# A two-layer graph network with two expert mixtures: table preparation and beta additions split over several readings of node numbers, dense windows computed ahead, and ScalarE's copies of one group placed between the normalisings of the next

## The chip, the cores and the metric

The kernel runs on one core of a Trainium2 chip. Its engines work side by side, each with its own list of instructions: TensorE (matmul, PE in the rows; PEld is its weight load), VectorE (DVE), ScalarE (ACT), GpSimd (POOL) and SyncE (SP, here a queue of DMA orders). They wait for each other by semaphores. The metric is device microseconds (us) of the core, and a kernel's time is the median of several runs. Three runs of the kernel before were timed: 2623.54, 2625.29 and 2627.82 us, the median 2625.29.

## The reference

There are 3125 nodes with 256 features and 103125 edges, the loops included, sorted by destination. Four residual blocks follow each other, each on the layer-normalised nodes:

```python
x = x + gat(_layernorm(x), src, dst, W, attn_l, attn_r)      # edge attention, 8 heads of 32, elu
x = x + moe0(_layernorm(x), ...)   # 6 experts, top 2, three layers of 256: relu, relu, linear
x = x + sage(_layernorm(x), ...)   # relu(x @ W_self + mean(x[src] over dst) @ W_neigh + b)
x = x + moe1(_layernorm(x), ...)   # 16 experts, top 2, 256 -> 512 -> 256, then
                                   # layernorm(x + moe) * gamma + beta
```

For the mean over neighbours the kernel needs, for each edge, the number of its source and of its destination. The sources are split into a tile of 128 nodes and a row in it, the destinations into windows of 10.

## The kernel before, in words

Nodes stand in 25 tiles of 128 rows; five tiles make a group, so there are five groups. The stages run one after the other: an opening, the edge attention over 51 batches of edges (the first 1400 us), the routing and the experts of the first mixture (names that begin with x_), the blend (s_), the neighbour sums, called dense (g_), the routing and experts of the second mixture (y_), and the last combination. Each engine's list is in the order in which the program writes it; nothing reorders it later.

**Mixtures (`run_experts`).** Tokens were scattered by expert into a table in DRAM, and a tile here is 256 tokens of one expert: 28 tiles in the first mixture, 34 in the second. The steps of a tile are: SyncE fetches its rows (`x_xr`), TensorE turns them (L1581, four transpositions), ScalarE copies them out (`take`), TensorE and ScalarE run the hidden layers, TensorE the output layer, VectorE adds the output bias (`add_bias`, L1655), and GpSimd scatters the result. Buffers are double. `across` writes these steps out as a pipeline: each step of a tile stands one tile behind the step ahead of it, first in a written-out head, then in a loop of two tiles per body, then in a written-out end. On VectorE the first step is `read_ids` (L1643): it takes the node numbers out of a turned tile's rows. Only after that reading does SyncE fetch the rows of the tile two further on into the same buffer:

```python
            def next_rows(t):
                frm = first_row(t.at(ES))
                sp.wait_ge(ids_ready, t.count())
                sp.dma_start(xr[t.u][:], frm).then_inc(rows_in[t.u], 16)
```

SyncE's queue is in order too: behind the fetch of a tile's rows stand the weights of its three layers (L1095), each ordered when the matmuls of the tile two back have left the buffer.

After the third reading VectorE does a piece of other work, `meanwhile`. In the first mixture that is `prepare_groups`, the tables that the dense stage needs (the least node of each chunk, a division of the source numbers into tile and row, the number of rounds, slots); in the second it is `add_beta`, five additions of beta to the residual x, which first wait for beta and gamma. Then VectorE waits for the mixture's biases (`e_consts`).

**Blend.** For each group VectorE adds the experts' outputs and takes mean and variance, GpSimd computes the scales (L1914), ScalarE normalises the five tiles (L2004) and casts the group to bf16 (L2008, `cast_first`), VectorE subtracts to get what the cast left (`first_rest`), ScalarE casts that (L2012, `cast_second`), and VectorE subtracts again. For each of the five tiles TensorE turns it (L1979), ScalarE copies it (L2018, `take`), TensorE multiplies it with W_self, after a short product for the bias (L1988), and ScalarE copies the sum into `own` (L2022, `keep`). ScalarE's order in a group is: five normalisings, first cast, second cast of the group before, five pairs of copies.

**Dense.** There are 34 batches of 24 chunks of 128 edges. For each, VectorE copies two columns into `now` (L1002, L1003), compares them with a table to get one-hot matrices (L1010, L1011), TensorE counts edges per source and cell and multiplies the counts with the three bf16 parts of the nodes (L915), and the sums are folded by destination (L925) and added by VectorE into `accT` (L1023). The batches run once per round (`rounds2`), which is one round for this input; `by_rank` writes a head, a loop and an end of three batches. Each round begins with `set_windows` (L971 to L984), which computes each edge's cell and each batch's slot and base for the current turn, and ends with `next_turn`.

## Time and profile before

| | |
|---|---|
| median of three runs | 2625.29 us |
| the profiled execution's own time | 2623.8 us |
| its span in the trace | 2621.9 us |
| TensorE busy, matmul (PE) / weight load (PEld) | 1977.2 us, 75% / 1425.1 us, 54% |
| VectorE busy (DVE) | 1409.8 us, 54% |
| ScalarE busy (ACT) | 449.2 us, 17% |
| GpSimd busy (POOL) | 1054.9 us, 40% |
| TensorE's mean granted clock, share of full | 0.799 |

The busy shares are means over stages of very different kinds, so the stage has to be read before a share says anything. The profile's matmul records are pipelined and can lie over each other, so a sum of a group's records can be larger than the time it took. A row of the order of time begins with its start and its length; the bracket at its end says how long the engine was idle before it, and what ended that.

### The profile page before, as it was taken

To read this page: it belongs to the slowest core of one execution; us is meant where nothing else is said; L and a number is where in the kernel's file an instruction comes from. 1 tells how busy PE (TensorE), PEld (TensorE's weight loads), DVE (VectorE), ACT (ScalarE), POOL (GpSimd) and SP (SyncE) were. 2 spreads that over 40 slices of the span, in tenths; PEclk is the share of its full clock that TensorE was granted. 3 is DMA by queue.
4 is the path that set the end of the run, shared out by engine and by line. 5 is a ranking of instruction groups with operands and counts; after the bars stand their busy time and mean duration, and the time that the engine had idled before them with its cause. 6 is when DMAs were issued, how large, how long until landed. Compare 5 with 4: busy or idle time off the path is not lost. (4 is left out here: it accounts for less than half of the span.)

```text
span 2621.9 us, 34282 instructions
## 1 busy us (share of the span) xinstructions
PE 1977.2 (75%) x8967; PEld 1425.1 (54%) x8967; DVE 1409.8 (54%) x4310; ACT 449.2 (17%) x1027; POOL 1054.9 (40%) x1088
## 2 busy tenths in 40 slices
PE   5457788887877887888835399469999997199980
PEld 4134444444444444444423288339999986188870
DVE  6445555555555555555656411559888857221117
ACT  2000000000000000000012134243333320032221
POOL 1666666666666666666206133200000003522221
PEclk9677777777777777777865699679999997599995
DMA  6444444444444444444222277429900002266654
GB/s 197 108 109 123 123 113 124 123 121 113 125 123 120 115 123 123 120 114 125 68 73 90 83 232 234 140 51 233 229 21 0 0 8 64 98 200 216 213 159 149
DMA packets 255966, 321.41 MB, mean 123 GB/s; under 512 B 64440, under 2 KB 207522, under 8 KB 255767
## 3 DMA queue, kind: packets, MB, share of 16 engines
q1 hardware_dynamic: 198464, 174.84, 24.6%
q0 software_dynamic: 50208, 138.59, 19.3%
q10 hardware_dynamic: 7238, 7.39, 1.0%
q14 instruction: 40, 0.33, 0.0%
q8 instruction: 16, 0.26, 0.0%
HBM read 217.43 MB, written 103.68 MB: 122 GB/s over the span
## 5 line engine op out<-in xcount | busy, mean ns | idle before, releaser
L517 POOL DMA_INDIRECT f_buf<-ftab,scol x806 | 789.0, 979 | 449.4 <-issue 244.2
L630 PE MATMUL ps<-f_buf,f_hot_e 128*128 128x265 f32 x1632 | 382.5, 391 | 10.7 <-issue 7.6
L630 PEld LDWEIGHTS ps<-f_buf,f_hot_e 128*128 128x128 f32 x1632 | 320.6, 197 | 82.2 <-issue 18.8
L915 PE MATMUL ps<-nb_parts,g_counts 128*120 128x256 bf16 x2550 | 306.7, 273 | 0.0
L915 PEld LDWEIGHTS ps<-nb_parts,g_counts 128*120 128x120 bf16 x2550 | 283.6, 133 | 1.9
L609 PE MATMUL ps<-f_diag,f_ones 128*128 128x512 f32 x204 | 182.1, 1046 | 92.8 <-issue 59.4
L784 DVE TENSOR_TENSOR f_buf<-f_buf,ps 128x1024 f32<-128x1024 f32 x204 | 235.4, 1217 | 17.7 <-issue 16.7
L1011 DVE TENSOR_SCALAR g_cell_hot<-nb_table,g_now 128x250 bf16<-128x250 int16 x816 | 230.0, 282 | 0.0
L1010 DVE TENSOR_SCALAR g_src_hot<-nb_table,g_now 128x128 bf16<-128x128 int16 x816 | 201.9, 247 | 28.6 <-PE ps L906 28.3
L600 PE MATMUL ps<-ident,f_left 128*128 128x512 f32 x204 | 189.4, 1084 | 20.6 <-ACT f_left L659 20.4
L1188 POOL MEMSET y_r_half<- 128x25 f32 x1 | 0.1, 122 | 435.4 <-POOLq L868 435.4
L793 DVE TENSOR_TENSOR f_st<-f_st,ps 128x265 f32<-128x265 f32 x51 | 22.0, 432 | 281.7 <-PE ps L636 281.7
L636 PE MATMUL ps<-f_part,f_place 128*128 128x265 f32 x102 | 54.4, 630 | 154.1 <-ACT f_part L674 154.1
L947 ACT CAST g_counts<-ps 128x500 bf16<-128x500 f32 x204 | 115.0, 580 | 228.7 <-PE ps L906 225.6
L1563 POOL DMA_INDIRECT ys<-y_y,y_to x68 | 65.4, 962 | 205.6 <-DVE y_y L1655 195.3
L609 PEld LDWEIGHTS ps<-f_diag,f_ones 128*128 128x128 f32 x204 | 55.0, 296 | 169.1 <-issue 125.8
L745 DVE TENSOR_REDUCE ps<-ps 128x8 f32<-128x1024 f32 x51 | 62.8, 1232 | 139.5 <-issue 115.6
L906 PE MATMUL ps<-g_cell_hot,g_src_hot 128*128 128x250 bf16 x816 | 120.0, 276 | 13.0 <-DVE g_cell_hot L1011 13.0
L1594 PE MATMUL ps<-y_eT,y_wts 128*128 128x256 f32 x544 | 124.0, 381 | 0.0
L1606 PE MATMUL ps<-y_wts,y_h 128*128 128x256 f32 x544 | 122.8, 379 | 0.0
L636 PEld LDWEIGHTS ps<-f_part,f_place 128*128 128x128 f32 x102 | 20.6, 251 | 176.7 <-ACT f_part L674 176.7
L1655 DVE TENSOR_TENSOR y_y<-ps,y_obias 128x256 f32<-128x256 f32 x68 | 25.7, 420 | 166.8 <-PE ps L1606 166.8
(457 smaller groups left out, 2787.4 us busy)
## 6 DMA issues: line engine op xcount, KB each, us to landing
y_wts<-in_L_ffn_w_dram SPq DMA_DIRECT2D x68, 512.0 KB, 4.1
xs<-zero_rows SPq DMA_DIRECT2D x33, 1032.0 KB, 16.7
x_wts<-in_L_ffn_expert_w_dram SPq DMA_DIRECT2D x84, 256.0 KB
xs<-zero_rows SPq DMA_DIRECT2D x51, 403.1 KB
f_buf<-ftab,scol POOLq DMA_INDIRECT x806
y_xr<-xs SPq DMA_DIRECT2D x34, 258.0 KB
x_xr<-xs SPq DMA_DIRECT2D x28, 258.0 KB
f_st<-state SPq DMA_DIRECT2D x51, 132.5 KB
```

Of the source, the lines that this page charges most:

```text
L517: nc.gpsimd.indirect_dma_start(out=buf[u][:, j, :], out_offset=None, in_=s.ftab, in_offset=bass.IndirectOffsetOnAxis(ap=s.scol[:, b * CB + ...
L600: nc.tensor.matmul(wide[:, w:w + 4, :], left[b.side][:].rearrange("p j h -> p (j h)"), bc(s.ident[:], 1, 4), start=True, stop=False)
L609: nc.tensor.matmul(wide2[:, h:h + 4, :], ones[:], diag[b.side][:, h:h + 4].rearrange("p h j w -> p h (j w)"), start=True, stop=False)
L630: last = nc.tensor.matmul(acc, hot_e[b.side][:, j, :], buf[b.slot][:, j, :], start=j == 0, stop=j == CB - 1)
L784: nc.vector.tensor_tensor(m, m, bc(ex[:, j:j + QJ, :], 3, HD), ALU.mult).then_inc(msg_ready, 1)
L906: last = nc.tensor.matmul(cells[b.bank(k)][:, j // GC, :], src_hot[:, at, 0:TP], cell_hot[:, at, :], start=j % GC == 0, stop=j % GC == GC - 1)
L915: last = nc.tensor.matmul(acc[b.side], counts[b.side][:, t, :], s.parts[:, t, n, :], start=t == 0 and n == 0, stop=t == NT - 1 and n == PA ...
L947: nc.scalar.copy(o, cells[b.bank(k)].rearrange("p g (t w) -> p g t w", w=W10)).then_inc(laid, 1)
L1010: nc.vector.tensor_scalar(src_hot[:, at, :], s.table[:, 0:128], now[b.side][:, 0, at:at + 1], None, ALU.is_equal)
L1011: last = nc.vector.tensor_scalar(cell_hot[:, at, :], s.table[:], now[b.side][:, 1, at:at + 1], None, ALU.is_equal)
L1594: last = nc.tensor.matmul(hid[k][t.u][:, f, :], wts[t.u][:, at + (c * n + f) * 128:at + (c * n + f + 1) * 128], frm[:, c, :], start=c == 0 ...
L1606: last = nc.tensor.matmul(out_ps[t.u][:, z, :], h[L - 1][t.u][:, c, z * 128:(z + 1) * 128], wts[t.u][:, at + c * D:at + (c + 1) * D], star ...
```

## The change

Four things are changed; the lists of TensorE, GpSimd and SyncE stay as they were.

- First mixture: `prepare_groups` is cut into six parts, and part n stands behind the n-th reading. So that six readings can be told apart, `across` writes out two bodies of the loop on VectorE (`peeled=2`). The last two parts also compute what the dense stage needs for its first turn: base, slot and cell, which become tiles that outlive the stages. The wait for the biases stands at the start of VectorE's list.
- Dense: `set_windows` at the start of a round is gone. The cells of a next turn are computed in the written-out end of a round, in the step after the last batch, and its slots and bases behind it.
- Second mixture: the five additions of beta stand one each behind the first five readings, the wait for beta and gamma behind the first.
- Blend: on ScalarE, one normalising of a group alternates with the copies of one tile of the group before.

```diff
@@ stage_dense, VectorE
-            def set_windows():
...
+            def set_cells():
                 by_chunk = lambda x: x[:].rearrange("p (g j) -> p g j", j=GC)
                 nc.vector.tensor_scalar(fc[:], s.gmin[:], turn_at[:], None, ALU.add)
+                dve.drain()
+                nc.vector.tensor_tensor(by_chunk(t1), s.dcol[:, 0:NC].rearrange("p (g j) -> p g j", j=GC), bc(fc[:], 2, GC), ALU.subtract)
+                dve.drain()
+                number_cells(nc, dve, s, t1[:])
...
             with dve.Fori(0, rounds2(dve)) as q:
-                set_windows()
-
                 def step(b, on):
...
+                    if isinstance(b.i, int) and b.i == NDB:
+                        next_turn()
+                        set_cells()
 
                 by_rank(dve, q, 3, step)
-                next_turn()
+                set_slots()
@@ run_experts, VectorE
-                if isinstance(t.b, int) and t.n == ES:
-                    meanwhile(dve)
-                    dve.wait_ge(e_consts, n_consts)
+                if isinstance(t.b, int) and t.n < len(meanwhile):
+                    meanwhile[t.n](dve)
...
+            dve.wait_ge(e_consts, n_consts)
             nc.vector.tensor_scalar(places[:], s.iota[:, 0:TM * TH], 128.0, s.part[:, 0:1], ALU.mult, ALU.add)
-            across(dve, bodies(dve), [read_ids] + [skip] * L + [add_bias, skip])
+            across(dve, bodies(dve), [read_ids] + [skip] * L + [add_bias, skip], peeled=2)
@@ beta_parts
+            if b == 0:
+                dve.wait_ge(gb_in, 32)
+            x = s.x[:, b * BT:(b + 1) * BT, :]
+            nc.vector.tensor_tensor(x, x, bc(s.beta[:], 1, BT), ALU.add)
...
@@ table_parts
+        on.tensor_scalar(s.base[:], s.bmin2[0:1, :], float(N), None, ALU.min)
+        dve.drain()
+        on.tensor_tensor(s.slot[:], s.slot0[:], s.bmin2[:], ALU.subtract)
+
+    def first_cells(dve):
+        on.tensor_tensor(by_chunk(t1), s.dcol[:, 0:NC].rearrange("p (g j) -> p g j", j=GC), bc(s.gmin[:], 2, GC), ALU.subtract)
+        dve.drain()
+        number_cells(nc, dve, s, t1)
+
+    return [first_nodes, source_tiles, source_rows, count_rounds, first_slots, first_cells]
@@ blend, ScalarE
-            for b in range(NB):
...
-                normalise(b)
-                cast_first(b)
-                if b:
-                    cast_second(b - 1)
-                in_turn(BT, [lambda j: take(b * BT + j), follow])
+            for b in range(NB + 1):
+                for j in range(BT):
+                    if b < NB:
+                        normalise(b, j)
+                    if b:
+                        take((b - 1) * BT + j)
+                        if j:
+                            keep((b - 1) * BT + j - 1)
+                    if b == NB and j == 1:
+                        cast_second(NB - 1)
+                if b < NB:
+                    cast_first(b)
+                if b:
+                    keep(b * BT - 1)
+                    if b < NB:
+                        cast_second(b - 1)
```

Three places in the lists of instructions follow, each before and after. On VectorE at the start of the first mixture, before: three readings of `x_ids`, then the tables (`nb_table`, `nb_gmin`, `x_gmax` and `nb_bmin` are tables and least or largest node numbers; `accT` is scratch here).

```order
L1643 SCALAR_TENSOR_TENSOR x_ids<-x_xr,x_serves 128x2 x3
L1829 CAST nb_table<-x_cells 128x250
L1830 CAST accT<-scol 128x816
L1831 TENSOR_REDUCE nb_gmin<-cmin 128x408
L1832 TENSOR_REDUCE x_gmax<-cmax 128x408
L1833 TENSOR_REDUCE nb_bmin<-cmin 128x34
L1835 TENSOR_TENSOR x_gmax<-x_gmax,nb_gmin 128x408
L1836 TENSOR_TENSOR x_reach<-nb_gmin,nb_bmin 128x408
L1838 SCALAR_TENSOR_TENSOR x_reach<-nb_gmin,x_reach 128x408
```

The same place after, from the end of the first part to the third reading; L131 to L145 are the division of the source numbers (`nb_qcol`).

```order
L1835 TENSOR_REDUCE nb_bmin<-cmin 128x34
L1642 SCALAR_TENSOR_TENSOR x_ids<-x_xr,x_serves 128x2
L131 TENSOR_SCALAR nb_qcol<-accT 128x816
L133 CAST x_whole<-nb_qcol 128x816
L135 CAST nb_qcol<-x_whole 128x816
L137 SCALAR_TENSOR_TENSOR accT<-nb_qcol,accT 128x816
L139 TENSOR_TENSOR nb_qcol<-nb_qcol,accT 128x816
L141 TENSOR_SCALAR accT<-nb_qcol 128x816
L143 TENSOR_TENSOR accT<-accT 128x816
L145 TENSOR_TENSOR nb_qcol<-nb_qcol,accT 128x816
L1642 SCALAR_TENSOR_TENSOR x_ids<-x_xr,x_serves 128x2
```

The second reading stands behind the first part of the tables, the third behind the division; the subtractions of L1835 and L1836 before stand behind the third reading now.

On VectorE at the start of the dense stage, before: the load of the number of rounds, then the windows (`g_fc` to `g_cell`), then the first copies into `g_now`.

```order
L886 TENSOR_LOAD nb_rounds
L886 ISA x2
L1028 UNCONDITIONAL_BRANCH
L971 TENSOR_SCALAR g_fc<-nb_gmin,g_turn_at 128x408
L972 TENSOR_SCALAR g_bfirst<-nb_bmin,g_lap_at 128x34
L973 TENSOR_SCALAR g_slot<-nb_slot,g_turn_at 128x34
L975 TENSOR_SCALAR g_base<-g_bfirst 1x34
L976 TENSOR_TENSOR g_slot<-g_slot,g_bfirst 128x34
L977 TENSOR_TENSOR g_t<-dcol,g_fc 128x816
L979 TENSOR_SCALAR g_cell<-g_t 128x816
L981 SCALAR_TENSOR_TENSOR g_cell<-g_t,g_cell 128x816
L982 TENSOR_TENSOR g_t<-g_t,nb_qcol 128x816
```

The same place after.

```order
L885 TENSOR_LOAD nb_rounds
L885 ISA x2
L1026 UNCONDITIONAL_BRANCH
L1000 COPY g_now<-nb_rcol 128x24
L1001 COPY g_now<-nb_cell 128x24
L1005 ISA
L1008 TENSOR_SCALAR g_src_hot<-nb_table,g_now 128x128
L1009 TENSOR_SCALAR g_cell_hot<-nb_table,g_now 128x250
```

The ten instructions of the windows are gone from here; the first copies come straight behind the branch, and take the cells from the persistent `nb_cell`.

On ScalarE in the blend, before, from the end of one group to the fourth sum of the next (`s_h0` and `s_h1` are the two buffers of normalised nodes, `s_hT0` and `s_hT1` those of turned tiles, `ps` the matrix engine's sums).

```order
L2022 COPY own<-ps 128x256 x2
L2004 ACTIVATE s_h1<-x,s_shift,s_rstd 128x256 x5
L2008 CAST nb_parts<-s_h1 128x5x256
L2012 CAST nb_parts<-s_rest0 128x5x256
L2018 COPY s_hT1<-ps 128x256
L2018 COPY s_hT0<-ps 128x256
L2022 COPY own<-ps 128x256
L2018 COPY s_hT1<-ps 128x256
L2022 COPY own<-ps 128x256
L2018 COPY s_hT0<-ps 128x256
L2022 COPY own<-ps 128x256
```

The same place after, from the end of one pass into the next.

```order
L2052 COPY s_hT0<-ps 128x256
L2056 COPY own<-ps 128x256
L2042 CAST nb_parts<-s_h1 128x5x256
L2056 COPY own<-ps 128x256
L2046 CAST nb_parts<-s_rest0 128x5x256
L2038 ACTIVATE s_h0<-x,s_shift,s_rstd 128x256
L2052 COPY s_hT1<-ps 128x256
L2038 ACTIVATE s_h0<-x,s_shift,s_rstd 128x256
L2052 COPY s_hT0<-ps 128x256
L2056 COPY own<-ps 128x256
L2038 ACTIVATE s_h0<-x,s_shift,s_rstd 128x256
L2052 COPY s_hT1<-ps 128x256
```

The five normalisings that stood together stand one by one between the copies of the group before, and the first cast stands ahead of the last copy of that group's sums.

## Rows read from the trace of the kernel before

**Rows 1.** Stretches by stage: PE, PEld, DVE, ACT, POOL busy, clock, DMA share, GB/s.

```profile
1475.00:1655.00 180.00, 163.54 (x784) 142.35 (x784) 50.86 (x167) 63.23 (x140) 52.89 (x55) 0.95 0.64 193
1663.00:1754.00 91.00, 53.91 (x175) 33.48 (x175) 49.40 (x126) 41.27 (x85) 12.46 (x11) 0.71 0.22 75
1754.00:2158.00 404.00, 388.50 (x3502) 375.27 (x3502) 333.38 (x1787) 127.76 (x239) 0.00 (x0) 0.97 0.40 87
...
2291.00:2545.00 254.00, 249.02 (x1212) 219.01 (x1213) 41.64 (x139) 73.20 (x170) 61.55 (x64) 0.98 0.65 202
```

**Rows 2.** Order of time on VectorE, first mixture: start, length, instruction, idle before.

```profile
1476.50 0.22 DVE L1643 SCALAR_TENSOR_TENSOR x_ids<-x_xr,x_serves 128x2 f32<-128x2 f32 x1 [4.88 <-PE ps L1581]
...
1481.65 0.29 DVE L1829 CAST nb_table<-x_cells 128x250 int16<-128x250 int32 x1
...
1485.23 0.58 DVE L1835 TENSOR_TENSOR x_gmax<-x_gmax,nb_gmin 128x408 f32<-128x408 f32 x1
...
1487.38 0.57 DVE L131 TENSOR_SCALAR nb_qcol<-accT 128x816 f32<-128x816 f32 x1
...
1494.35 1.01 DVE L1841 SCALAR_TENSOR_TENSOR nb_rcol<-nb_qcol,accT 128x816 f32<-128x816 f32 x1
...
1496.43 0.15 DVE L131 TENSOR_SCALAR x_turns<-x_most 128x1 f32<-128x1 f32 x1
...
1501.45 0.15 DVE L131 TENSOR_SCALAR x_gcol<-part 128x1 f32<-128x1 f32 x1
...
1505.13 0.22 DVE L1643 SCALAR_TENSOR_TENSOR x_ids<-x_xr,x_serves 128x2 f32<-128x2 f32 x1
```

**Rows 3.** Order of time on TensorE, first mixture: the turning of tiles.

```profile
1484.77 0.60 PE L1581 MATMUL ps<-ident,x_xr 128*128 128x128 f32 x4
...
1490.39 0.60 PE L1581 MATMUL ps<-ident,x_xr 128*128 128x128 f32 x4
...
1508.09 1.12 PE L1581 MATMUL ps<-ident,x_xr 128*128 128x128 f32 x4 [11.92 <-DMA x_xr<-xs]
...
1517.46 0.60 PE L1581 MATMUL ps<-ident,x_xr 128*128 128x128 f32 x4
```

**Rows 4.** Order of time on SyncE's queue, first mixture, behind the fetch of rows.

```profile
1506.65 2.64 SPq L1095 DMA_DIRECT2D x_wts<-in_L_ffn_expert_w_dram  x3
```

**Rows 5.** The page's DMA issues: count, KB each, median us from issue to landing.

```profile
y_wts<-in_L_ffn_w_dram SPq DMA_DIRECT2D x68, 512.0 KB, 4.1
```

**Rows 6.** Order of time in the blend: ScalarE, TensorE and GpSimd.

```profile
1677.45 2.57 ACT L2004 ACTIVATE s_h<-x,s_shift,s_rstd 128x256 f32<-128x256 f32 x5 [28.33 <-POOL s_shift L1914]
...
1683.88 0.63 PE L1979 MATMUL ps<-ident,s_h 128*128 128x128 f32 x2
...
1686.04 0.29 POOL L1914 TENSOR_TENSOR s_shift<-s_nmean,s_rstd 128x5 f32<-128x5 f32 x1
...
1686.63 0.64 PE L1979 MATMUL ps<-ident,s_h 128*128 128x128 f32 x2
...
1692.09 0.37 ACT L2022 COPY own<-ps 128x256 f32<-128x256 f32 x1 [0.90 <-PE ps L1990]
...
1695.00 1.26 ACT L2008 CAST nb_parts<-s_h 128x1280 bf16<-128x1280 f32 x1
...
1697.74 0.39 PE L1988 MATMUL ps<-s_brows,s_ones 3*128 3x256 bf16 x1 [3.80 <-ACT s_hT L2018]
...
1702.60 0.38 PE L1979 MATMUL ps<-ident,s_h 128*128 128x128 f32 x2
...
1704.09 0.38 PE L1979 MATMUL ps<-ident,s_h 128*128 128x128 f32 x2
...
1753.72 0.37 ACT L2022 COPY own<-ps 128x256 f32<-128x256 f32 x1 [0.90 <-PE ps L1990]
```

**Rows 7.** Order of time on VectorE: the start of the dense stage, and an addition in its end.

```profile
1755.38 0.43 DVE L971 TENSOR_SCALAR g_fc<-nb_gmin,g_turn_at 128x408 f32<-128x408 f32 x1 [0.86 <-issue]
...
1761.21 0.18 DVE L1002 COPY g_now<-nb_rcol 128x24 f32<-128x24 f32 x1
...
2149.66 0.42 DVE L1023 TENSOR_TENSOR accT<-accT,ps 128x256 f32 x1 [9.32 <-PE ps L925]
```

More of the change, by code:

```diff
@@ L1695, in tail_bodies, with across @@
     return -(-(n_steps - 1) // ES)
-def across(eng, bodies, steps):
+def across(eng, bodies, steps, peeled=0):
     ahead = len(steps) - 1
     end = tail_bodies(len(steps)) * ES
-    for turn in range(ahead):
-        for lag, step in enumerate(steps[:turn + 1]):
-            step(Tile(0, turn - lag))
-    with eng.Fori(0, bodies) as b:
+    for n in range(ahead + peeled * ES):
+        for lag, step in enumerate(steps):
+            if n >= lag:
+                step(Tile(0, n - lag))
+    with eng.Fori(peeled, bodies) as b:
         for u in range(ES):
@@ L1810, in _, with table_parts @@
             finish(NB - 1)
[L1813 removed]
+def table_parts(nc, s, sb, cells, numbered):
+    on = nc.vector
     whole = sb("whole", [128, NC], I32)
@@ new lines, in count_rounds @@
+    def count_rounds(dve):
+        floor_div(on, dve, turns[:], most[:], W10, u2[:], u1[:])
+        on.tensor_reduce(most[:], reach[:], AX_X, ALU.max)
+        dve.drain()
+        on.tensor_scalar(most[:], most[:], float(W10 - 1), None, ALU.add)
+        dve.drain()
+        floor_div(on, dve, laps[:], most[:], W128, u2[:], u1[:])
+        on.tensor_scalar(turns[:], turns[:], 1.0, None, ALU.add)
+        on.tensor_scalar(laps[:], laps[:], 1.0, None, ALU.add)
+        dve.drain()
+        on.tensor_scalar(s.lim2[:], turns[:], float(W10), None, ALU.mult)
+        on.tensor_tensor(s.rounds2[:], turns[:], laps[:], ALU.mult)
+        dve.drain()
@@ L1837, in prepare_groups @@
     dve.drain()
[L1838 to L1841 removed]
+    nc.vector.tensor_tensor(s.cell[:], s.cell[:], t1, ALU.mult)
     dve.drain()
[L1843 removed]
```

126 lines of the change are left out of this document (57 added, 69 removed).

## The prediction

> **What bounds the kernel now.** I read the busy time of each engine by stage first [rows 1], then the order of time in the two places where TensorE rests. The edge stage of layer 0 fills the first half of the span and is not touched. In the first mixture TensorE is busy 163.5 of 180 us, in the neighbour sums ("dense", 1754 to 2158) 388.5 of 404, in the second mixture 249.0 of 254: it is the bound of all three, and only a gap of its own can be won back there. In the blend (1663 to 1754) nobody is full: 53.9 of 91 us on TensorE, 49.4 on VectorE, 41.3 on ScalarE, so it is a chain of hand-overs.
>
> The gap in the first mixture is one: TensorE turns tiles at 1484.77 and 1490.39, 5.62 us apart, then rests 11.92 us for the rows of the next tile (1508.09) and takes 9.37 us to the one after (1517.46) [rows 3]. VectorE shows why. It reads the node numbers of the first tiles, then runs 23.5 us of table instructions from 1481.65 on, and reads those of the fourth tile only at 1505.13 [rows 2]; the fetch of rows waits for that reading. At the pace of 5.62 the turning at 1517.46 would have come at 1490.39 + 11.24 = 1501.6, so the block costs 15.8 us, of which 9.37 - 5.62 = 3.75 us are the slower matmuls after the rest.
>
> **First mixture: tables in six parts.** Nothing is saved in instructions; the parts stand behind the first six readings. Their lengths from the starts in rows 2: first part 1481.65 to 1485.23, 3.58 us; second (the division) 1487.38 to 1494.35, 6.97; third 1485.23 to 1487.38 and 1494.35 to 1496.43, 4.23; fourth to 1501.45, 5.02; fifth to 1505.13, 3.68; new beside the old are base, slot and the cells, which the dense stage computes today in 5.83 us with three additions that fall away [rows 7], so about 5.4. Sum 28.9 us. With six readings (0.22 each) and three additions of a bias (about 1.4 each, an estimate from the reading-to-reading steps) VectorE has 34.4 us of work for six tiles of 5.62 = 33.7: it is just over TensorE's pace while the parts last, and level again a tile or two later.
>
> Step by step: the first reading ends at 1476.72 [rows 2], the first part at 1480.3, the second reading at 1480.5, the second part at 1487.5, the third reading at 1487.7. From the end of a reading to the turning of its rows it takes 1505.35 to 1508.09, 2.74 us [rows 2, 3], so the fifth tile can be turned at 1490.4: on time. Behind that reading SyncE's queue holds the next weights, some 1.1 us per order (three in 2.64 us plus the first's start) [rows 4], so tile 3's first layer is ordered at 1489.0. Its landing is not in the trace; a tile's rows of like size need at most 2.74, the second mixture's weights, twice as large, 4.1 [rows 5]. So they are there at 1491.6 to 1493.1 where TensorE wants them at 1490.8: a stall of 0.8 to 2.3 us, I take 2. The fourth reading comes at 1492.3 instead of 1505.13, and each later fetch is 3 us or more ahead of need. I add 1.3 us for VectorE's 0.7 over pace and one more late order. Gain 15.8 - 3.3 = 12.5 us; best 15.0 (stall 0.8 only), least 15.8 - 2.3 - 0.8 - 3.75 = 8.9 us, if the small stalls bring the slow clock back for one stretch as the long one does now. The biases that VectorE now waits for at the start were waited for by ScalarE at the start already, so that wait ends nothing later.
>
> **Dense stage.** At its start VectorE computes windows from 1755.38 to 1761.21 before the first copy into `now`, while TensorE has nothing [rows 7]. With them done, the stage begins 5.83 us earlier, and as TensorE is busy for 388.5 of 404 us after it [rows 1], all of it reaches the end. The next turn and its cells, executed though there is one turn, now stand in the tail: some 5.4 us and the short turn arithmetic, under 7 us in all, between two additions where VectorE waits 9.32 us for the last folds [rows 7]. Hidden; without that wait it would cost up to 7. At the very end seven one-column instructions give way to four short ones: a few tenths less. I take 6.0 us gained, 5.8 to 6.4.
>
> **Blend: ScalarE's order.** Today each group of five tiles runs normalise, first cast, second cast, then the five copies in and out of the matrix engine: from 1677.45 to 1754.09, 76.6 us, 15.3 per group [rows 6]. After each group TensorE is empty until the next copies (3.80 us before 1697.74), and its clock falls: in a group the first tiles go 2.75 us apart (1683.88 to 1686.63), the last 1.49 (1702.60 to 1704.09), and the mean granted clock of the stage is 0.71 [rows 1, 6], between the levels 1.2 and 2.4 GHz. Now the copies of a group lie between the normalisings of the next. The price: the first copies wait for the second group's factors, 1686.04 + 0.29 = 1686.3, some 5 us later than today. The gain is the period. From a group's last copy to the next first multiplication it took 5.3 us (five normalisings 2.57, two casts of 1.26, a copy); four normalisings (2.0) and the first cast (1.26), which now runs beside the last multiplication, leave it: 2.05. With fast tiles a period is 5 x 1.49 + 2.05 + 0.7 (what of the first cast isn't covered) = 10.2, and VectorE's 49.4 / 5 = 9.9 us per group [rows 1] just fits under it, so it can't be less. With three slow tiles and two fast ones it is 11.2 + 2.4 = 13.6. The first group starts slow; for the three others I take the middle, 11.9, since the shorter rest is neither the 3.80 after which the clock was low nor none. The last group: 10.2. End: 1686.3 + 13.6 + 35.7 + 10.2 = 1745.8, a gain of 8.3 us; all fast 15.2, all slow 1.3.
>
> **Second mixture: beta in five parts.** TensorE is busy 98% there [rows 1]: today's block costs nothing, so its division gives nothing. The wait for beta and gamma moves from the third reading to the first; behind it stand the second reading and its fetch, which is for the fourth tile, two tiles of work away. Cost 0; the bounds are -0.5 and, if the constants land far later than the 4.1 us of rows 5, +2.
>
> **Sum.** 12.5 + 6.0 + 8.3 = 26.8 us off the profiled execution's own 2623.8 (span 2621.9 and 1.9 around it), 2597.0. The median of the runs shown is 1.5 above that execution; I say 2597.5.
>
> **Rivals.** (a) The clock falls in every group of the blend all the same. For it: the stage's mean clock of 0.71 with a rest in each group, and a rest of over 2 us that stays. Against it: the rest is shorter and the two transpositions of the next group now fall into it. Then the blend gives 1.3 instead of 8.3: 2604.5. The Trainium skill (TensorE: Matmul & The Clock Gate, HAM oscillation — how this bites in real kernels) says that a loop which puts a wait between its bursts of matmuls has the clock fall and rise again in each pass and pays each time; rows 6 agree for the kernel as it is, no row shows it for the shorter rest.
> (b) VectorE becomes the bound of six tiles in the first mixture: its 34.4 us against 33.7 with stalls at several tiles, each with slow matmuls after it. Then two stretches of 3.75 are lost and the stall is 4: 15.8 - 11.5 = 4.3 instead of 12.5, 2605.5.
> (c) Slower: the blend becomes serial. A group's copies now stand behind the next group's factors, which need VectorE's statistics, which stand behind a subtraction that waits for ScalarE's second cast. If that cast were the one just ahead, a period would be VectorE's 9.9, GpSimd's 1.6 and a group's 11.2, 22.7 us instead of 12.3 on average: 41 us more, 2639. It decides when a pass of ScalarE needs the statistics started after the pass before. By the program the subtraction is two groups back, so one whole pass lies between; I leave it a small chance.
> (d) The stages' ends are set elsewhere (the last scattered rows of the first mixture, the last folds), and the gains stop there: within 5 us of 2625.
>
> **How the numbers follow.** The forecast 0.58, (a) 0.24, (b) 0.10, (d) 0.04, (c) 0.04. Best ends together: 15.0 + 6.4 + 15.2 = 36.6, 2588.7 by the medians; least ends 8.9 + 5.8 + 1.3 - 1 = 15, 2610.3. With the spread of the runs, 2587 to 2611 leaves out (c), (d) and the corner where (a) and (b) meet. 0.2% is 5.3 us, about what a measurement of this kernel can tell from no change: faster by more 0.92, within 0.04, slower 0.04.
>
> **What would show it.** First mixture: no wait of TensorE for `x_xr` above 3 us, readings two to seven each followed by a part, a short wait of TensorE ahead of the fourth tile's first layer. Blend: group to group 10 to 14 us, ScalarE's first copy after the second group's factors, mean clock above 0.71 (a low one speaks for (a)). Dense: `now` copied within 1 us of the stage's first load, the cells of the next turn inside a wait for folds. Second mixture: the same length. A wait of VectorE for ScalarE's second cast ahead of its additions would speak for (c).

## The result, and the profile after

The changed kernel takes 2584.4 us (median of 8 runs, 2579.7 to 2592.4), the kernel before 2625.2 (8 runs, 2617.1 to 2627.8). The ratio is 0.985, its 95% interval 0.983 to 0.987: a gain of 40.8 us where 27.7 were forecast, and 2.6 us below the low end of the range. The profiled execution took 2585.5 us, its span 2583.6, 38.3 less than the span before.

Where the 38.3 us went is read by the first and last instruction of each stage in the two traces:

| piece | before | after | change | forecast |
|---|---|---|---|---|
| start to the first turned tile of the first mixture | 1475.3 | 1474.2 | -1.2 | 0 |
| first mixture, first to last turned tile | 160.5 | 150.0 | -10.5 | -12.5 |
| blend, first normalising to last copy | 76.2 | 64.0 | -12.2 | -8.3 |
| last copy to the first copy into `now` | 7.5 | 2.0 | -5.5 | -6.0 |
| dense, first to last copy into `now` | 362.0 | 361.1 | -0.9 | 0 |
| second routing, first to last send of GpSimd | 78.4 | 70.0 | -8.4 | not in the sum |
| second mixture, first to last turned tile | 235.0 | 235.2 | +0.2 | 0 |

The stretches of the stages after, in the columns of [rows 1]:

```profile
1474.00:1643.00 169.00, 162.03 (x784) 140.51 (x784) 54.54 (x174) 63.10 (x140) 52.84 (x55) 0.98 0.68 205
1652.00:1731.00 79.00, 45.81 (x175) 30.15 (x175) 49.56 (x128) 40.21 (x85) 11.97 (x11) 0.75 0.26 87
1731.00:2127.00 396.00, 387.62 (x3502) 374.38 (x3502) 333.43 (x1785) 127.49 (x238) 0.00 (x0) 0.98 0.39 88
2251.00:2506.00 255.00, 249.57 (x1211) 219.44 (x1212) 41.48 (x138) 73.05 (x170) 62.55 (x64) 0.98 0.66 206
```

VectorE runs 4317 instructions where it ran 4310, the other engines as many as before; the rests between them are shorter. In the blend TensorE's busy time fell from 53.9 to 45.8 us with the same 175 instructions, which is the clock.

**First mixture.** TensorE's turning of tiles, with the four waits between them that the trace lists, answers to [rows 3]; VectorE's fourth and seventh reading of node numbers answers to [rows 2], and the orders on SyncE's queue behind the seventh to [rows 4]:

```profile
1483.91 0.60 PE L1580 MATMUL ps<-ident,x_xr 128*128 128x128 f32 x4
1489.53 0.60 PE L1580 MATMUL ps<-ident,x_xr 128*128 128x128 f32 x4
1490.98 1.99 PE L1593 MATMUL ps<-x_eT,x_wts 128*128 128x256 f32 x8 [0.84 <-ACT x_eT L1617]
...
1496.26 0.60 PE L1580 MATMUL ps<-ident,x_xr 128*128 128x128 f32 x4
...
1509.29 1.97 PE L1593 MATMUL ps<-x_eT,x_wts 128*128 128x256 f32 x8 [0.80 <-ACT x_eT L1617]
...
1519.50 1.99 PE L1605 MATMUL ps<-x_wts,x_h 128*128 128x256 f32 x8 [0.47 <-DMA x_wts<-in_L_ffn_expert_w_dram]
1521.33 0.60 PE L1580 MATMUL ps<-ident,x_xr 128*128 128x128 f32 x4
1523.14 1.97 PE L1593 MATMUL ps<-x_eT,x_wts 128*128 128x256 f32 x8 [1.21 <-DMA x_wts<-in_L_ffn_expert_w_dram]
1528.39 0.60 PE L1580 MATMUL ps<-ident,x_xr 128*128 128x128 f32 x4
```

```profile
1490.68 0.22 DVE L1642 SCALAR_TENSOR_TENSOR x_ids<-x_xr,x_serves 128x2 f32<-128x2 f32 x1
...
1509.90 0.21 DVE L1642 SCALAR_TENSOR_TENSOR x_ids<-x_xr,x_serves 128x2 f32<-128x2 f32 x1
```

```profile
1510.28 0.37 SPq L1540 DMA_DIRECT2D x_xr<-xs  x1
1512.08 4.99 SPq L1094 DMA_DIRECT2D x_wts<-in_L_ffn_expert_w_dram  x3
```

The rest of 11.92 us is gone; the fourth reading stands at 1490.7 where it stood at 1505.1. In its place there are small losses: from 1489.53 to 1528.39 six steps take 38.9 us where 5.62 each would be 33.7. Two of the losses are waits for weights, 0.47 and 1.21 us; weights are ordered behind a late reading, the three of a tile over 5 us here. Two are put down to ScalarE's copies of turned rows, 0.84 and 0.80 us. For the other 1.8 us the trace lists no wait.

**Blend.** ScalarE's first normalising of each pass, the first copy of the last pass and the last copy of sums (answering to [rows 6]), and TensorE's rest ahead of the second group's multiplication:

```profile
1674.75 0.60 ACT L2038 ACTIVATE s_h<-x,s_shift,s_rstd 128x256 f32<-128x256 f32 x1 [5.03 <-POOL s_shift L1947]
...
1688.78 0.60 ACT L2038 ACTIVATE s_h<-x,s_shift,s_rstd 128x256 f32<-128x256 f32 x1
...
1689.70 0.28 PE L2021 MATMUL ps<-s_brows,s_ones 3*128 3x256 bf16 x1 [2.28 <-ACT s_hT L2052]
...
1699.22 0.60 ACT L2038 ACTIVATE s_h<-x,s_shift,s_rstd 128x256 f32<-128x256 f32 x1 [0.55 <-POOL s_shift L1947]
...
1710.61 0.60 ACT L2038 ACTIVATE s_h<-x,s_shift,s_rstd 128x256 f32<-128x256 f32 x1
...
1722.00 0.65 ACT L2052 COPY s_hT<-ps 128x256 f32<-128x256 f32 x2
...
1729.80 0.37 ACT L2056 COPY own<-ps 128x256 f32<-128x256 f32 x1 [0.90 <-PE ps L2023]
```

The passes are 14.0, 10.4, 11.4, 11.4 and 8.2 us. The granted clock shows why; it is the number behind the five engines' busy times in two stretches of the changed kernel's blend, the first group and the rest, and, in the fence under them, in the later groups of the kernel before:

```profile
1665.80:1686.00 20.20, 11.52 (x32) 7.07 (x33) 14.88 (x47) 9.09 (x20) 2.82 (x4) 0.53 0.59 195
1686.00:1730.30 44.30, 34.29 (x144) 23.08 (x144) 26.59 (x53) 31.12 (x66) 2.81 (x4) 0.92 0.00 1
```

```profile
1692.40:1754.10 61.70, 42.37 (x140) 26.34 (x140) 27.24 (x60) 34.16 (x70) 4.09 (x6) 0.78 0.06 21
```

The first group runs at the low level, and from the second on the clock is high for all but two short falls. Before, it was 0.78 over the four later groups. Of the 12.2 us that the stage lost, 8.1 are TensorE's own busy time and 4.1 the rests between its instructions.

**Dense.** The first copy into `now` stands 1.2 us behind the stage's two memsets, and the cells of the next turn lie between two additions of the end, which still wait (answering to [rows 7]):

```profile
1731.83 0.18 DVE L1000 COPY g_now<-nb_rcol 128x24 f32<-128x24 f32 x1 [1.23 <-issue]
...
2109.44 0.42 DVE L1021 TENSOR_TENSOR accT<-accT,ps 128x256 f32 x1 [5.04 <-PE ps L924]
...
2115.36 1.01 DVE L1896 TENSOR_TENSOR nb_cell<-nb_cell,g_t 128x816 f32<-128x816 f32 x1
2119.38 0.42 DVE L1021 TENSOR_TENSOR accT<-accT,ps 128x256 f32 x1 [2.65 <-PE ps L924]
```

**Second routing.** No instruction of it was changed, and its scattering, from GpSimd's first send of tokens to the last of fifty, is 8.4 us shorter. Before, TensorE's products for the fifth group's scores end by their record at 2237.42 + 4.45 = 2241.87, VectorE starts on the scores 19.45 us later, and GpSimd, which meanwhile scatters the groups before it, runs dry for 8.57 us:

```profile
2237.42 4.45 PE L1235 MATMUL ps<-y_r_gw,y_r_xT 128*128 128x16 f32 x20 [0.74 <-ACT y_r_xT L1284]
...
2256.96 0.96 POOL L1185 DMA_INDIRECT xs<-own,y_r_pos  x1 [0.30 <-issue]
...
2261.32 0.24 DVE L1374 TENSOR_TENSOR y_r_score<-ps,y_r_gb 128x80 f32<-128x80 f32 x1 [20.48 <-remote]
...
2266.50 0.96 POOL L1185 DMA_INDIRECT xs<-own,y_r_pos  x1 [8.57 <-DVE y_r_pos L1424]
```

VectorE starts 3.40 us after the end of the fortieth send (2256.96 + 0.96 = 2257.92), when GpSimd has nothing left to send, and needs 5.18 us more to the positions of the last ten: that is the 8.57. After, the same hand-over is 3.49 us late, and GpSimd never stops:

```profile
2204.90 4.45 PE L1234 MATMUL ps<-y_r_gw,y_r_xT 128*128 128x16 f32 x20 [0.74 <-issue]
...
2212.84 0.24 DVE L1373 TENSOR_TENSOR y_r_score<-ps,y_r_gb 128x80 f32<-128x80 f32 x1 [7.34 <-remote]
```

"Remote" says that the trace knows no instruction that ended at that moment; the producer had long been done. By the program VectorE waits there for the products of the scores alone.

### The profile page after: what moved, and what is told of

The parts are those of the page before. It is cut to its first block and busy times, and to the rows that moved or that the text cites. A ratio compares the mean times of both kernels' runs of the same rounds, so it can differ in the third digit from the quotient of the medians.

```text
span 2583.6 us, 34246 instructions
## 1 busy us (share of the span) xinstructions
PE 1938.6 (75%) x8967; PEld 1407.8 (54%) x8967; DVE 1413.8 (55%) x4317; ACT 447.5 (17%) x1027; POOL 1054.4 (41%) x1088
## 5 line engine op out<-in xcount | busy, mean ns | idle before, releaser
L630 PEld LDWEIGHTS ps<-f_buf,f_hot_e 128*128 128x128 f32 x1632 | 315.2, 193 | 77.5 <-issue 14.7
L600 PE MATMUL ps<-ident,f_left 128*128 128x512 f32 x204 | 188.2, 1078 | 21.3 <-ACT f_left L659 20.5
L636 PE MATMUL ps<-f_part,f_place 128*128 128x265 f32 x102 | 61.0, 699 | 170.3 <-ACT f_part L674 170.3
```

Of the source, the lines that this page charges most:

```text
L600: nc.tensor.matmul(wide[:, w:w + 4, :], left[b.side][:].rearrange("p j h -> p (j h)"), bc(s.ident[:], 1, 4), start=True, stop=False)
L630: last = nc.tensor.matmul(acc, hot_e[b.side][:, j, :], buf[b.slot][:, j, :], start=j == 0, stop=j == CB - 1)
```

## The experiments

All runs of one group were made beside the kernel before on one chip; its medians in the four groups were 2622.1, 2622.9, 2626.3 and 2626.8 us, so ratios are compared and not times of different groups.

### First group: the parts undone, and the stall of the routing

The kernel before a second time, without an edit.

> The kernel before, profiled a second time. In its first trace GpSimd waits 8.6 us for the positions of the fifth group while the second mixture's tokens are scattered, because VectorE stood 20.5 us ahead of that group's scores; after the change that wait is 7.3 us and GpSimd never stops. Theory A (the stall belongs to the kernel before, by where its VectorE instructions fall): again a wait of VectorE of about 20 us there and 8 to 9 us of GpSimd without work, time 2623 to 2627. Rival B (the stall is chance from run to run): a wait of VectorE anywhere from 1 to 20 us, GpSimd's pause gone, and the time some 8 us lower, about 2617.

Measured: 2621.9 us in the one run, VectorE's wait 15.5 us, GpSimd's pause 6.0, the scattering 76.0 us. The stall is there again, though not of one size.

ScalarE's old order put back into the changed kernel:

```diff
-            for b in range(NB + 1):
-                for j in range(BT):
...
+                normalise(b)
+                cast_first(b)
+                if b:
+                    cast_second(b - 1)
+                in_turn(BT, [lambda j: take(b * BT + j), follow])
```

> The changed kernel with ScalarE's old order in the blend. Theory A (the parts add up): the blend is 76 us from the first normalising to the last copy instead of 64, and the time is 2584.4 + 12.3 = 2596.7 (2594 to 2599). Rival B (the stages after the blend shift with it and take something back or add, above all the scattering of the second mixture): the blend loses its 12 us but the total moves by less than 6 or more than 18 us, 2588 or 2604.

Measured: 2603.4 us, ratio 0.993 (0.992 to 0.995). The blend took 83.9 us, more than the 76.2 of the same order in the kernel before, and the scattering stayed at 70.2. The total is the one of rival B, but not by its way: the stages behind it hardly moved, the blend itself got 19.9 us longer, and neither theory had that. In each of the five groups TensorE's turnings of the third, fourth and fifth tile go at the slow pace, 2.75 us apart; in the second group:

```profile
1686.80 0.63 PE L2012 MATMUL ps<-ident,s_h 128*128 128x128 f32 x2
1689.55 0.64 PE L2012 MATMUL ps<-ident,s_h 128*128 128x128 f32 x2
1692.31 0.63 PE L2012 MATMUL ps<-ident,s_h 128*128 128x128 f32 x2
```

In [rows 6] the last tiles of a group went 1.49 us apart. The old order has a rest in every group, and how many of a group's tiles run at the high level differs from trace to trace: 75.8 to 76.2 us in five traces of it, 80.1, 81.8 and 83.9 in three. TensorE's busy time goes with it, from 53.4 to 61.6 us, and the length less that busy time is 22.3 or 22.4 us in all eight. What decides the clock is not shown: a blend that started at 1677.5 took 76.2 us, one at 1678.7 took 81.8.

All six parts together behind the third reading:

```diff
-                if isinstance(t.b, int) and t.n < len(meanwhile):
-                    meanwhile[t.n](dve)
+                elif isinstance(t.b, int) and t.n == ES:
+                    for part in meanwhile:
+                        part(dve)
```

> The changed kernel with all six parts of the tables together behind the third reading of the first mixture, as the tables stood before (with the cells, 29 us long). Theory A: TensorE rests 12 us and more for the rows of the fifth tile, and the last tile is turned 10 to 16 us later than in the changed kernel: 2595 to 2601. Rival B (the gain of the first mixture came from the waits, or from the two bodies written out, and not from the division): under 3 us of difference, 2584 to 2587.

Measured: 2602.1 us, ratio 0.992 (0.991 to 0.994); the first mixture 165.5 us instead of 150.0, with a rest of TensorE of 17.64 us for `x_xr`. Theory A by the stage, the time 1 us above its range. The early wait for the biases and the written-out bodies stay in this version, so the division itself is what won.

GpSimd's sends of the fourth group held until the fifth group's positions are there:

```diff
-                pool.wait_ge(placed, b + 1)
+                pool.wait_ge(placed, NB if second and b == 3 else b + 1)
```

> The kernel before, with one wait changed: in the second mixture's routing GpSimd scatters the fourth group only when the fifth group's positions are there, so nothing is sent while VectorE reads the fifth group's scores. Theory A (VectorE's stall of 20.5 us comes from GpSimd's sends beside it): the wait ahead of the scores falls under 8 us, GpSimd pauses a few us instead of 8.6, and the time is 3 to 7 us less than before, 2618 to 2622. Rival B (the stall has another cause, such as the loading of VectorE's instructions): VectorE stands some 20 us all the same and GpSimd's pause grows to 20 us, so 8 to 12 us slower, 2633 to 2637.

Measured: 2621.8 us, ratio 1.000 (0.999 to 1.001). VectorE's wait fell to 7.2 us, and ended 2.1 us behind the last send; GpSimd's pause was 7.3 us. The stall follows the sends, as theory A said, but the pause that takes its place costs as much: the scattering took 77.2 us, and the 3 to 7 us of the theory did not come.

### Second group

GpSimd sends nothing until the fifth group's positions are there:

```diff
+                if second and b == 0:
+                    for k in range(3, NB):
+                        scale(k)
-                pool.wait_ge(placed, b + 1)
+                pool.wait_ge(placed, NB if second else b + 1)
```

> The kernel before, with GpSimd sending nothing of the second mixture's tokens until the fifth group's positions are there. In every run so far TensorE's last score product ends by its record and its semaphore reaches VectorE 3 to 19 us later. Theory A (the sends beside it hold that semaphore back): without sends VectorE's wait ahead of the fifth group's scores is under 1.5 us, as for the groups before, and the kernel is some 25 to 35 us slower because the fifty sends of 1.27 us stand alone. Rival B (the place in TensorE's or VectorE's program does it, as by a late load of instructions): a wait of 7 to 20 us stays.

Measured: 2648.5 us in the one run, 25.6 more than the kernel before, as theory A said. The hand-over of the scores:

```profile
2229.60 4.45 PE L1238 MATMUL ps<-y_r_gw,y_r_xT 128*128 128x16 f32 x20 [0.74 <-ACT y_r_xT L1287]
...
2234.09 0.24 DVE L1377 TENSOR_TENSOR y_r_score<-ps,y_r_gb 128x80 f32<-128x80 f32 x1 [3.91 <-PE ps L1238]
```

2229.60 + 4.45 = 2234.05: VectorE starts 0.04 us behind the last product. With nothing sent beside it the hand-over is prompt, so the sends are what delays it.

The change's three persistent tiles allocated in the kernel before, and used by nobody:

```diff
+            s.cell, s.slot, s.base = sb("cell", [128, NC], F32), sb("slot", [128, NDB], F32), sb("base", [1, NDB], I32)
```

> The kernel before, with the three persistent tiles of the change allocated at the same place and used by nobody, so that every later tile has the address that it has after the change. Theory A (the shorter scattering of the second mixture, 70 instead of 76 to 78 us, comes from the work that moved and from when it falls): no change, 2620 to 2625. Rival B (it comes from the addresses): the scattering takes 70 to 71 us and the time falls to 2613 to 2616.

Measured: 2623.4 us, ratio 1.000 (0.999 to 1.001), the scattering 77.4 us. Theory A: the addresses are not it.

The windows computed again at the start of the dense round:

```diff
+                set_cells()
+                set_slots()
...
-                    if isinstance(b.i, int) and b.i == NDB:
-                        next_turn()
-                        set_cells()
...
-                set_slots()
+                next_turn()
```

> The changed kernel with the dense stage's windows computed again at the start of the round (the six parts stay). Theory A (the parts add up): the stage starts 5.5 us later and the time is 2590 (2588 to 2592). Rival B (the routing after it changes with the phase at which it starts): the scattering of the second mixture goes back to 74 to 78 us, and the time to 2594 to 2599.

Measured: 2597.6 us, ratio 0.990 (0.989 to 0.992). The stage starts 6.2 us later than in the changed kernel (8.2 us from the last copy to `now`, 2.0 there), and the scattering is 77.0 us with a wait of VectorE of 18.5. This looked like rival B.

ScalarE's new order in the kernel before, and nothing else:

> The kernel before with nothing but ScalarE's new order in the blend. Theory A (what the order is worth is set by where the group's rest falls against the rise and fall of TensorE's clock): the blend takes 63 to 66 us where it took 76, and the time is 2607 to 2611, 12 us less than before and not the 19 that its undoing cost in the changed kernel. Rival B (the new order is worth 19 to 20 us anywhere): the blend takes 56 to 58 us, the time is 2602.

Measured: 2609.4 us, ratio 0.994 (0.993 to 0.996), the blend 62.9 us. Theory A by its numbers.

### Third group

The changed kernel a second time, without an edit.

> The changed kernel, profiled a second time. So far the scattering of the second mixture took 76.0 to 78.4 us in every kernel that computes the dense windows at the start of the round, and 70.0, 70.2 and 73.8 us in the three that don't. Theory A (where the windows stand decides it): 70 to 71 us again, the wait of VectorE ahead of the fifth group's scores under 8 us, time 2582 to 2587. Rival B (chance): a scattering of 74 to 78 us.

Measured: 2597.6 us, ratio 0.988 (0.987 to 0.990), a gain of 28.7 us and not 40.8. The scattering was 74.5 us with a wait of 11.5 (rival B), the blend 58.7, the first mixture 150.4, and the untouched stages ahead of it 8.9 us longer than in the first trace of the change.

Nine idle copies at the start of the dense stage:

```diff
+            for _ in range(9):
+                nc.vector.tensor_copy(t1[:], s.dcol[:, 0:NC])
+                dve.drain()
```

> The changed kernel with nine idle copies of 816 columns on VectorE at the start of the dense stage, in all about as long as the windows that stood there (5.5 to 6 us), so that everything behind comes later and no other order changes. Theory A (the time at which the routing falls decides how long the sends hold TensorE's semaphore): the scattering is again 76 to 78 us, and the kernel 12 to 14 us slower than the changed one, 2596 to 2599. Rival B (the code at the end of the dense stage decides it): the scattering stays at 70 to 71 us, and the kernel is 5 to 6 us slower, 2590.

Measured: 2605.7 us, 8.1 more than the changed kernel beside it. The scattering was 72.2 us. Coming 6 us later does not bring the stall back; the 8.1 us lie between the two theories, and in its one trace the blend was 67.0 us against 58.7.

The windows alone (tables, cells and slots in one block, beta in one piece, the old order in the blend; made from the changed kernel, whose written-out bodies and early wait for the biases stay):

> The windows of the dense stage alone: the kernel before, with the first turn's cells, slots and bases computed in one block with the tables behind the third reading, beta in one piece and ScalarE's old order in the blend. Theory A (the gain of the scattering comes with the windows): the dense stage starts 5.5 us sooner, the block is 5 us longer, the scattering falls to 70 to 74 us: 2614 to 2619. Rival B (the gain needs the other parts): the scattering stays at 76 to 78 us, 2621 to 2624.

Measured: 2633.0 us, ratio 1.002 (1.001 to 1.003), slower than before: both theories missed. The stage does start 5.5 us sooner and the scattering was 72.6 us, but the block is longer (first mixture 163.9 us) and the old order fell into a slower place of the clock (blend 80.1). What the windows win was given back in the other two stages, 3.4 and 3.9 us against the first trace of before.

Two parts of the tables moved into the first routing, the others behind every second reading, the copy of the number table last:

```diff
+            for part in early.parts[:2]:
+                part(dve)
...
+            meanwhile = {2 * n: part for n, part in enumerate(early.parts[2:] + [number_table])}
```

> A version that should beat both: the changed kernel with the first two parts of the tables (10.5 us) moved to the end of VectorE's list in the first routing, where it waits 18.6 us for GpSimd's last sends, and the other parts behind the first, third, fifth and seventh reading instead of six in a row. Theory A (what is left of the first mixture's stalls, some 5 us, comes from VectorE's late readings in a row): the turnings of the first mixture take 145 us instead of 150, and the time is 2578 to 2581. Rival B (the sends of the routing slow VectorE there, and the stage starts later): the gain of 5 us is eaten, 2583 to 2588.

Measured: 2593.5 us, ratio 0.986 (0.984 to 0.988), 4.1 less than the changed kernel beside it. The first mixture takes 145.0 us, as theory A said: TensorE turns tiles 5.62 us apart from the fifth on. The time stayed above both ranges, which were set against 2584.4. The scattering of the second mixture was 79.1 us in its trace, the longest of all, in a kernel whose windows are moved.

### Fourth group: a pause of the sends

GpSimd waits ahead of the fourth group's sends until VectorE has read the fifth group's scores:

```diff
+                if b == 3 and second:
+                    pool.wait_ge(taken, NB)
```

> The kernel before, with GpSimd waiting, ahead of the fourth group's sends in the second mixture's routing, until VectorE has read the fifth group's scores, and no longer. Theory A (the sends hold TensorE's semaphore and a pause frees it): the sends stop for some 2 to 4 us, the scattering takes 71 to 74 us instead of 76 to 78, and the time is 3 to 6 us less than before. Rival B (the hold-up is not freed by a pause): GpSimd stands 10 us or more, the scattering takes 80 us and over, 3 to 8 us slower.

Measured: 2627.9 us, ratio 1.000 (0.998 to 1.001). The scattering was 73.5 us and GpSimd's pause 4.3, near what theory A said; the time did not fall, and that part of the theory failed. The hold-up is not gone: it stands one hand-over sooner, at the ranks of the fourth group, whose products end at 2247.63 and which VectorE takes up 8.75 us later, 2.25 us after the thirtieth send:

```profile
2247.40 0.23 PE L1253 MATMUL ps<-y_r_run,y_r_ones_bf 128*128 128x80 bf16 x1
...
2253.17 0.96 POOL L1187 DMA_INDIRECT xs<-own,y_r_pos  x1 [0.30 <-issue]
...
2256.38 0.24 DVE L1420 TENSOR_TENSOR y_r_spot<-ps,y_r_region 128x80 f32<-128x80 f32 x1 [8.63 <-DMA x<-in_x_dram]
...
2258.44 0.96 POOL L1187 DMA_INDIRECT xs<-own,y_r_pos  x1 [4.30 <-DVE y_r_score L1376]
```

By the program VectorE waits there for the ranks alone, whatever the bracket names. So in this trace GpSimd would have stood for the fourth group's positions without the added wait too.

The changed kernel a third time:

> The changed kernel, a third trace, beside the kernel before on the same chip. Theory A (the parts give 32 us and what is beyond that is chance): 27 to 36 us less than before, with a scattering of 70 to 79 us, the total following it. Rival B (the shorter scattering is the change's own): a scattering of 70 to 71 us and 38 to 42 us less than before.

Measured: 2600.7 us, ratio 0.989 (0.986 to 0.992), 26.2 us less than before, 0.8 under the range of theory A, with a scattering of 74.0 us; rival B is out.

The pause in the version with the tables in the first routing, and in both routings:

> The version with two parts of the tables in the first routing, and with the pause of the sends in the second. Theory A: the scattering takes 71 to 74 us (79.1 without the pause), and the time is 4 to 7 us less than the version without, that is some 37 to 41 us less than before. Rival B (the pause costs as much as it frees): within 2 us of the version without it, 31 to 35 us less than before.

> The same with the pause in the first mixture's routing too, where GpSimd stood 3 to 6 us for the fifth group's positions in every trace. Theory A: that scattering falls from 74 to 79 us to 71 to 73, and the time by 2 to 5 us more. Rival B (the slack there was already used up; the pause adds its own 2 to 3 us): the same or up to 3 us slower than with one pause.

Measured: 2591.5 us (ratio 0.985, 0.983 to 0.988), and 2589.2 us (0.985, 0.982 to 0.987): 9.2 and 11.5 us less than the changed kernel beside them, the second 37.7 less than before. The scatterings are 72.9 us, and in the last 73.1 and 72.8. The first mixture of the last one has TensorE busy without a gap, 144.94 of 146 us:

```profile
1482.00:1628.00 146.00, 144.94 (x714) 127.06 (x715) 40.93 (x149) 58.51 (x130) 44.87 (x46) 0.98 0.76 220
```

It beats both kernels in the group in which all were timed side by side. What the pauses are worth is not shown: the first version's 35.4 us less than before lie between the two ranges, its partner without the pause was timed in another group, and the 2.3 us of the second pause lie within the intervals.

## Why the prediction was wrong, step by step

Two terms of the sum failed. The blend's period was taken too long: 11.9 us for the middle passes and 10.2 for the last, where 10.4, 11.4, 11.4 and 8.2 were measured. And the second routing, which the sum put at nothing without a word on it, got 8.4 us shorter in the profiled pair.

**The parts, from the ratios.** The new order alone gives 0.58% (0.44 to 0.71). The changed kernel with the old windows, so the order, the tables and beta, gives 1.00%: 0.42% for tables and beta. With the old order, 0.66%: 0.24% for the windows. The order and the windows without the tables give 0.76%, where 0.58 + 0.24 = 0.82 would be expected. Each difference is uncertain by some 0.2%, since the intervals are about 0.14% to either side, and the windows' goes across two groups of runs. In us of 2623: blend 15, tables 11, windows 6, together 32.5, or 1.24%. The changed kernel itself gave 1.49, 1.17 and 1.08% in its three measurements, 1.25 on average.

**First mixture, forecast 12.5, measured 10.5 in the trace and 11 by ratio.** The mechanism held: the rest of 11.92 us for `x_xr` is gone, and the fourth reading comes 14.4 us sooner. The term for the small stalls was too small: 3.3 us were taken for one stall and one late order, and it was 5.1 over six steps. With the same parts spread wider the steps are gone (145.0 us), so VectorE's late readings in a row cause them; only 1.7 us of them stand as waits for weights. Rival (b), two stretches at the low clock, did not come: the granted clock of the stage rose to 0.98.

**Dense, forecast 6.0, measured 5.5 in the trace and 6 by ratio.** As worked out; the next turn's cells lie under a wait, and 2.65 us of that wait are left.

**Blend, forecast 8.3, measured 12.2 in the trace and 15 by ratio: this step failed, by its size.** The start was right: the first copies waited for the second group's factors, 5.03 us. The passes were forecast as 13.6, three of 11.9 and 10.2, and came as 14.0, 10.4, 11.4, 11.4 and 8.2. "I take the middle, 11.9, since the shorter rest is neither the 3.80 after which the clock was low nor none" was 2.5 us too long over the three: with rests of 1.8 to 2.9 us the clock was high in most of the four later groups (0.92). The last pass has no normalising left in it, and 10.2 did not take that out, 2.0 us. The sums were not sound either. With its own rest of 2.05 + 0.7 us, a period with three slow tiles is 14.0 and not 13.6, and 14.0 is what the first pass took. Nor do the bounds of 15.2 and 1.3 follow from its periods: a first pass of 13.6 and four of 10.2 give a gain of 13.4, four of 13.6 and one of 10.2 a gain of 3.2. There is a further reason, and no bound of the prediction held it: what the order is measured against isn't fixed. The old order took 75.8 to 83.9 us, the new one 58.7 to 67.0. The length less TensorE's busy time is 22.3 or 22.4 us with the old order and 17.9 to 19.0 with the new: the shorter rests themselves save 3 to 4.5 us, and all beyond that is the pace at which TensorE runs the same instructions.

Rival (a) had the clock fall in every group all the same; in the changed kernel's first trace it fell in two of the four later groups, and for a part of each. The Trainium skill (TensorE: Matmul & The Clock Gate, HAM oscillation — how this bites in real kernels) says that a loop with a wait between its bursts of matmuls starts each pass at the low clock. The old order agrees at its plainest in the run with 83.9 us, where each group's tiles go 2.75 us apart; the new order, with the shorter rest, mostly escapes it.

**Second mixture, forecast 0, measured +0.2.** TensorE's pace hid the additions before and hides them now.

**What was not in the sum: the second routing, 8.4 us.** The prediction read the stages that the change touches and never the two routings between them. There the trace of before already showed GpSimd waiting 8.57 us in the middle of its sends, a stage in which 8 us could come or go without any edit there. The sum's error in the profiled pair is then: blend 3.9, routing 8.4, dense 0.4 (0.9 of its length less 0.5 of its start), the stages ahead 1.2, less 2.0 of the first mixture, 11.9 us; the forecast for the span was 2595.1, measured 2583.6, 11.5 apart, the rest lying in the stages' hand-overs.

**What is shown, and what stays open.** Shown: the sends hold the hand-over of the fifth group's scores back (0.04 us late without them, 1.6 to 19.5 with them). The longest hold-ups last until GpSimd has nothing left to send: in five traces (the kernel before, with the idle tiles, with the new order, the changed kernel with the old windows, and the version with tables in the first routing) VectorE starts 3.2 to 3.6 us after the end of the fortieth send, and in the four runs in which the fourth group's sends were held or paused the late hand-over (in one of them that of the ranks) came 2.1 to 2.4 us after the thirtieth. In eight others it ended while sends were going out. The scattering gets longer when the hold-up outlasts GpSimd's work in hand: with a wait of VectorE up to 7.4 us GpSimd never stopped and the scattering was 70.0 to 72.2 us, with 9.5 GpSimd stood 2.6 us, with 11.5 to 13.0 it stood 5 us, with 15.5 to 20.5 it stood 6 to 9 us. Not shown: why a hold-up ends early in one execution and not in another. With the windows at the start the scattering was 76.0 to 78.4 us in five traces (the kernel before twice, with the tiles, with the new order, and the changed kernel with the old windows); with the windows moved 70.0 to 74.5 in seven, and 79.1 in one. So there is a tendency of some 4 us with the windows, which neither the addresses nor a delay of the same length explains, and one run against it. Rival (d) is out, since the gains arrive at the end; rival (c) too, since no pass waited for a cast of the pass before.

The first measurement of the change, 1.49%, holds the parts and a routing at its short end; in the two later groups the same kernel gave 28.7 and 26.2 us, where the forecast was 27.7. That these agree is luck, and does not save the blend's term, which was 4 to 7 us too small, with the first mixture's 2 us too large.

The 12 to 15 us between the first gain and the later ones stay open in part. In the third and fourth group of runs the stages ahead of the first mixture are longer in every trace, whatever the kernel (first turned tile at 1479.3 to 1485.0 us, against 1471.3 to 1477.4 in all others), while the median of the kernel before was only 1 to 2 us higher than in the first measurement. No trace of the kernel before, unedited, stands in those groups, so it can't be said what made up for it there. From its first trace to its second the changed kernel lost 8.9 us in those stages and 4.5 in the second routing, and won 5.3 in the blend.

## What to carry to other kernels

Work of VectorE that stands in one block ahead of a hand-over can be cut and laid behind the hand-overs, but only in pieces that leave VectorE under the pace of the bound engine; where a stage waits at its end anyway, put the largest pieces there. A stage of short bursts is worth what the clock does in its rests, so both the gain and the baseline of such an edit can differ from trace to trace, and a range for it should span the two levels. One pair of traces is not enough to give a stage its last 10 us here. Read also the stages that the change does not touch for waits that another timing could remove or add.

## What the runs showed of the hardware

While GpSimd issues indirect DMAs back to back (1.27 us from start to start), a finished product of TensorE reached VectorE 1.6 to 19.5 us late at the last of five hand-overs of scores, in every trace of the second routing in which sends ran beside it; the scores of the earlier groups were handed over within 2.7 us, but the ranks of the fourth group once 8.75 us late. Where the sends stopped first, the hand-over came 2.1 to 3.6 us after the last of them, in nine traces. The same instructions in the same order took 75.8 to 83.9 us in the blend; TensorE's busy time, 53.4 to 61.6 us, makes up the whole difference, while VectorE's stayed at 41.3 to 41.5.
